# The weight splitting of a one-layer language model tower, reordered between ScalarE, VectorE and GpSimd

## The diff under test

The second and fourth wqk chunks are rounded by halves: ScalarE the query half, VectorE the key half; the second chunk is loaded as two transfers. The low part of the third chunk's query half goes from GpSimd to VectorE, and that of the first chunk's wo half too. TensorE does the third chunk's first two terms before x and the third before the convolution. VectorE's list has the spos split behind the fourth chunk's low part, and the wo low parts in other places. ScalarE rounds the last v/o chunk before the second selection's copy, and TensorE multiplies the last v/o chunk before the second ext product.

```diff
@@ -165,6 +165,7 @@
         fb_loaded = sem("fb_loaded")
         fw_loaded = sem("fw_loaded")
         q0_loaded = sem("q0_loaded")
+        q1_loaded = sem("q1_loaded")
         qk_loaded = [sem(f"qk_loaded{c}") for c in range(NT)]
         vo_loaded = [sem(f"vo_loaded{c}") for c in range(NT)]
         stored = sem("stored")
@@ -173,7 +174,7 @@
         warm_ready = sem("warm_ready")
         small_split = sem("small_split")
 
-        wk0_hi_ready = sem("wk0_hi_ready")
+        wk_hi_ready = sem("wk_hi_ready")
         gather_issued = sem("gather_issued")
         wqk_hi_ready = sem("wqk_hi_ready")
         wk_lo_ready = sem("wk_lo_ready")
@@ -272,7 +273,8 @@
 
             sp.dma_start(raw_qk[:, 0, 0, :], wqk[0:P, 0, :]).then_inc(q0_loaded, 16)
             sp.dma_start(idx[:, :], x_idx).then_inc(idx_loaded, 16)
-            pair(raw_qk, wqk, 1, qk_loaded)
+            sp.dma_start(raw_qk[:, 1, 0, :], wqk[P:2 * P, 0, :]).then_inc(q1_loaded, 16)
+            sp.dma_start(raw_qk[:, 1, 1, :], wqk[P:2 * P, 1, :]).then_inc(qk_loaded[1], 16)
             for a in range(2):
                 sp.dma_start(raw_qk[:, 2, a, :], wqk[2 * P:3 * P, a, :]).then_inc(qk_loaded[2], 16)
             sp.dma_start(pos_sb[:, :, :], pos.rearrange("(j p) e -> p j e", p=P)).then_inc(pos_loaded, 16)
@@ -286,7 +288,7 @@
             sp.dma_start(gam[:, :], gamma).then_inc(affine_loaded, 16)
             sp.dma_start(bet[:, :], beta).then_inc(affine_loaded, 16)
             sp.wait_ge(wk_lo_ready, NT)
-            sp.wait_ge(wq_late_lo_ready, 2)
+            sp.wait_ge(wq_late_lo_ready, 1)
             sp.dma_start(raw_f[:, :, :], ffn_w.rearrange("(c p) n -> p c n", p=P)).then_inc(fw_loaded, 16)
             sp.dma_start(fb_bc[:, :], ffn_b.rearrange("(a n) -> a n", a=1).to_broadcast([P, T]))\
               .then_inc(fb_loaded, 16)
@@ -417,10 +419,8 @@
             constants()
             gather()
             pool.wait_ge(xs_ready, NT)
-            wq_late_lo_part(2)
             tok_h()
             wq_late_lo_part(3)
-            wvo_lo_part(0, 1)
             wvo_lo_part(0, 0)
             wvo_lo_part(1, 0)
             wvo_lo_part(2, 0)
@@ -458,10 +458,10 @@
                 act.wait_ge(loaded[c], 2 * 16 if loaded is qk_loaded and c == 2 else 16)
                 copy(hi[:, c, :, :], raw[:, c, :, :]).then_inc(ready, 1)
 
-            def wq0_hi():
-
-                act.wait_ge(q0_loaded, 16)
-                copy(wqk_hi[:, 0, 0, :], raw_qk[:, 0, 0, :]).then_inc(wqk_hi_ready, 1)
+            def wq_hi(c, loaded):
+
+                act.wait_ge(loaded, 16)
+                copy(wqk_hi[:, c, 0, :], raw_qk[:, c, 0, :]).then_inc(wqk_hi_ready, 1)
 
             def tok_exp_rows(n, src):
                 act.wait_ge(tok_max, n + 1)
@@ -576,22 +576,22 @@
                 copy(f[:, i, :], o_bank[i][:, :], scale=fxs[:, i:i + 1]).then_inc(second_scaled, 1)
 
             act.dma_start(raw_qk[:, 0, 1, :], wqk[0:P, 1, :]).then_inc(qk_loaded[0], 16)
-            wq0_hi()
-            weight_hi(raw_qk, wqk_hi, 1, qk_loaded, wqk_hi_ready)
+            wq_hi(0, q0_loaded)
+            wq_hi(1, q1_loaded)
             weight_hi(raw_qk, wqk_hi, 2, qk_loaded, wqk_hi_ready)
             tok_x()
             tok_exp_rows(0, xs)
             act.wait_ge(conv_loaded, 3 * 16)
             tok_conv()
-            weight_hi(raw_qk, wqk_hi, 3, qk_loaded, wqk_hi_ready)
+            wq_hi(3, qk_loaded[3])
             tok_sel(0)
             weight_hi(raw_vo, wvo_hi, 0, vo_loaded, wvo_hi_ready)
             weight_hi(raw_vo, wvo_hi, 1, vo_loaded, wvo_hi_ready)
             tok_exp_rows(1, tok[0][:, :].rearrange("p (j e) -> p j e", j=NT))
             tok_ext(0)
             weight_hi(raw_vo, wvo_hi, 2, vo_loaded, wvo_hi_ready)
+            weight_hi(raw_vo, wvo_hi, 3, vo_loaded, wvo_hi_ready)
             tok_sel(1)
-            weight_hi(raw_vo, wvo_hi, 3, vo_loaded, wvo_hi_ready)
             for n in range(NT):
                 qk_hi_part(n)
             tok_ext(1)
@@ -708,12 +708,10 @@
                         pe.wait_ge(wqk_hi_ready, c + 1)
                     elif n == 1:
                         pe.wait_ge(wk_lo_ready, c + 1)
-                    elif c < 2:
+                    else:
                         pe.wait_ge(wq_lo_ready, c + 1)
-                    else:
-                        pe.wait_ge(wq_late_lo_ready, c - 1)
-                    if c == 0 and n == 0:
-                        pe.wait_ge(wk0_hi_ready, 1)
+                    if n == 0 and c != 2:
+                        pe.wait_ge(wk_hi_ready, (1, 2, 2, 3)[c])
                     for j in range(NT):
                         pe.matmul(acc[j][:, :], l[:, c, 0, cols(j)], r[:, c, 1, :],
                                   start=(c == 0 and n == 0), stop=False)
@@ -721,7 +719,7 @@
             def qk_last(tiles):
 
                 c = NT - 1
-                pe.wait_ge(wq_late_lo_ready, 2)
+                pe.wait_ge(wq_late_lo_ready, 1)
                 for j in tiles:
                     pe.matmul(acc[j][:, :], wqk_lo[:, c, 0, cols(j)], wqk_hi[:, c, 1, :], start=False, stop=True)\
                       .then_inc(qk_ps, 1)
@@ -737,9 +735,9 @@
                 for k, (n, j) in enumerate(order):
                     l, r = ((wvo_hi, wvo_hi), (wvo_hi, wvo_lo), (wvo_lo, wvo_hi))[n]
                     if pair == 0 and n == 1:
-                        pe.wait_ge(wo_lo_ready if c else wvo_lo_ready, c if c else 1)
+                        pe.wait_ge(wo_lo_ready, c + 1)
                     if pair == 0 and n == 2:
-                        pe.wait_ge(wvo_lo_ready, c + 2)
+                        pe.wait_ge(wvo_lo_ready, c + 1)
                     if pair == 1 and c == 0 and n == 0:
                         pe.wait_ge(qk_lo_ready, QK_ORDER.index(j) + 1)
                     ins = pe.matmul(vo_bank[j][:, :], l[:, c, 0, cols(j)], r[:, c, 1, :],
@@ -869,12 +867,11 @@
             warm_up()
             qk_terms(0, (0, 1, 2))
             qk_terms(1, (0, 1, 2))
-            qk_terms(2, (0,))
+            qk_terms(2, (0, 1))
             pe.wait_ge(consts, 9)
             tok_x()
-            qk_terms(2, (1,))
+            qk_terms(2, (2,))
             tok_conv()
-            qk_terms(2, (2,))
             tok_sel(0)
             tok_conv_t()
             qk_terms(3, (0, 1))
@@ -884,8 +881,8 @@
             vo_chunk(0, 1)
             tok_sel(1)
             vo_chunk(0, 2)
+            vo_chunk(0, 3)
             tok_ext(1)
-            vo_chunk(0, 3)
             vo_chunk(1, 0)
             z_t(0)
             vo_chunk(1, 1)
@@ -951,12 +948,12 @@
                 dve.wait_ge(small_split, 5)
                 sub(spos_lo[:, :, :], spos_f[:, :, :], spos_hi[:, :, :]).then_inc(small_split, 1)
 
-            def wk0_hi():
-                dve.wait_ge(qk_loaded[0], 16)
-                dve.tensor_copy(wqk_hi[:, 0, 1, :], raw_qk[:, 0, 1, :]).then_inc(wk0_hi_ready, 1)
+            def wk_hi(c):
+                dve.wait_ge(qk_loaded[c], 16)
+                dve.tensor_copy(wqk_hi[:, c, 1, :], raw_qk[:, c, 1, :]).then_inc(wk_hi_ready, 1)
 
             def wk_lo_part(c):
-                dve.wait_ge(wk0_hi_ready if c == 0 else wqk_hi_ready, c + 1)
+                dve.wait_ge(*((wqk_hi_ready, 3) if c == 2 else (wk_hi_ready, (1, 2, 2, 3)[c])))
                 sub(wqk_lo[:, c, 1, :], raw_qk[:, c, 1, :], wqk_hi[:, c, 1, :]).then_inc(wk_lo_ready, 1)
 
             def wq_lo_part(c):
@@ -1188,32 +1185,36 @@
 
             dve.memset(q_t[:, 0, 0:P], 1.0).then_inc(warm_ready, 1)
             constant_parts()
-            wk0_hi()
+            wk_hi(0)
             wk_lo_part(0)
             dve.wait_ge(gather_issued, 1)
             wq_lo_part(0)
+            wk_hi(1)
             wk_lo_part(1)
             wq_lo_part(1)
             wk_lo_part(2)
+            wq_lo_part(2)
             conv_parts()
             tok_xs()
             tok_x_lo()
+            tok_softmax(0)
+            wk_hi(3)
+            wk_lo_part(3)
             spos_parts()
-            tok_softmax(0)
+            tok_sel_lo(0)
+            tok_conv_max()
+            wo_lo_part(0)
             h_statistics(1, 0)
             h_means(1, 0)
-            wk_lo_part(3)
-            tok_sel_lo(0)
-            tok_conv_max()
             h_statistics(2, 2)
             wo_lo_part(1)
             tok_softmax(1)
+            wo_lo_part(2)
             h_statistics(3, 1)
-            wo_lo_part(2)
+            wo_lo_part(3)
             tok_sel_lo(1)
             h_means(3, 1)
             h_means(3, 2)
-            wo_lo_part(3)
             qk_lo_part(0)
             qk_lo_part(1)
             normalise(0)
```

## What the kernel has to compute

```python
x = emb_table[sequences] * sqrt(128) + positional_encoding       # (512, 128), transposed
y0 = concat([x, einsum('bjt,jk->bkt', softmax(x), spos0)])
y1 = concat([xc, einsum('bjt,jk->bkt', softmax(xc), spos1)])     # xc = conv(x)
h  = concat([y0, y1], axis=1)                                    # (512, 512)
h  = h + attn(layernorm(h))     # q, k, v from qkv; out @ o_proj; + residual
h  = h + ffn(layernorm(h))      # int8 weights and rows
```

## Baseline

| | |
|---|---|
| median of 3 runs | 91.43 us (90.78 to 91.92) |
| the profiled execution | 90.88 us, span 89.1 us on its slowest core |
| spans of the 8 cores | 88.2 to 89.1 us |
| TensorE busy | 79.6 us (89%) |
| VectorE busy | 63.8 us (72%) |
| GpSimd busy | 49.9 us (56%) |
| ScalarE busy | 43.2 us (49%) |
| TensorE busy, 14.0 to 23.3 us | 9.30 of 9.30 us |
| TensorE busy, 23.3 to 31.5 us | 7.46 of 8.20 us |
| TensorE busy, 31.5 to 39.0 us | 7.50 of 7.50 us |

### One profiled run, no edit

One profiled execution on the slowest core, in us unless ns is written; L12 is line 12 of the kernel. 1 busy time (PEld: TensorE's weight loads), 2 busy tenths in 40 slices (PEclk: granted clock), 3 DMA queues, 4 the chain that ended last, 5 costly groups with the idle time before them and its releaser, 6 DMA issues.

```text
span 89.1 us, 1323 instructions; the slowest of 8 cores (88.2 to 89.1 us)
## 1 busy us (share of the span) xinstructions
PE 79.6 (89%) x452; PEld 64.1 (72%) x452; DVE 63.8 (72%) x123; ACT 43.2 (49%) x93; POOL 49.9 (56%) x75
## 2 busy tenths in 40 slices
PE   5936899999998899999999999999999999998700
PEld 5923786877766587887799989889999767863500
DVE  0152658989386778998999299888657737889860
ACT  4021433685887908876082202440368548558200
POOL 5007844619977978889800610079953602677850
PEclk9999999999999999999999999999999999999985
DMA  1988926989979700000000000000000000030045
GB/s 39 264 179 239 284 73 147 280 219 309 248 177 263 144 1 4 0 4 4 7 0 0 0 0 0 0 0 7 0 0 0 0 0 0 3 115 0 0 166 187
DMA packets 4358, 7.49 MB, mean 84 GB/s; under 512 B 960, under 2 KB 1984, under 8 KB 4352
## 3 DMA queue, kind: packets, MB, share of 16 engines
q1 hardware_dynamic: 3792, 6.63, 28.1%
q10 hardware_dynamic: 432, 0.52, 1.9%
q0 software_dynamic: 128, 0.26, 1.3%
HBM read 6.36 MB, written 1.05 MB: 83 GB/s over the span
## 4 chain that ended last, share of the span: by engine, by line
PE 57%; DMA 18%; POOL 6%; ACT 6%; issue 5%; DVE 2%; SPq 1%; DVEq 0%; POOLq 0%
PE acc L648 13%; PE acc L768 13%; DMA raw_vo<-in_wvo 9%; PE acc L745 6%; PE tr L794 6%; DMA idx<-in_x_idx 5%; POOL wvo_lo L342 4%; DMA xs<-in_emb,idx 3%; PE acc L865 3%; PE tok L794 3%; PE acc L821 3%; PE acc L813 3%; PE acc L814 3%; ACT wvo_hi L455 2%; PE tok L757 2%
## 5 line engine op out<-in xcount | busy, mean ns | idle before, releaser
L455 ACT ACTIVATE wqk_hi<-acc 128x512 fp32r<-128x512 f32 x8 | 4.8, 599 | 12.9 <-PE acc L648 6.5
L648 PE MATMUL acc<-zt_hi,qk_hi 128*128 128x256 f32 x32 | 9.2, 286 | 0.0
L648 PE MATMUL acc<-zt_lo,qk_hi 128*128 128x256 f32 x32 | 9.0, 281 | 0.0
L648 PE MATMUL acc<-zt_hi,qk_lo 128*128 128x256 f32 x32 | 9.0, 281 | 0.0
L342 POOL TENSOR_TENSOR wvo_lo<-raw_vo,wvo_hi 128x512 fp32r<-128x512 f32 x5 | 7.8, 1587 | 1.2 <-ACT wvo_hi L455 1.1
L321 POOL DMA_INDIRECT xs<-in_emb,idx x4 | 4.7, 1175 | 5.4 <-DMA idx<-in_x_idx 4.7
L933 DVE TENSOR_TENSOR wqk_lo<-acc,wqk_hi 128x512 fp32r<-128x512 f32 x8 | 5.4, 679 | 3.2 <-ACT wqk_hi L455 3.1
L510 ACT ACTIVATE zt<-tok,bet,gam 128x128 f32<-128x128 f32 x16 | 6.1, 472 | 2.5 <-PE tok L757 2.5
L455 ACT ACTIVATE wqk_hi<-raw_qk 128x1024 fp32r<-128x1024 f32 (+1 forms) x4 | 3.8, 950 | 6.8 <-DMA raw_qk<-in_wqk 6.8
L382 POOL TENSOR_SCALAR raw_qk<-raw_qk 128x512 f32<-128x512 f32 x4 | 3.2, 791 | 6.8 <-issue 6.8
L933 DVE TENSOR_TENSOR wqk_lo<-raw_qk,wqk_hi 128x512 fp32r<-128x512 f32 x6 | 4.1, 691 | 3.5 <-POOL issued L325 1.7
(11 more groups left out here) (187 smaller groups left out, 247.1 us busy)
## 6 DMA issues: line engine op xcount, KB each, us to landing
raw_vo<-in_wvo SPq DMA_DIRECT2D x4, 512.0 KB, 8.9
raw_qk<-in_wqk SPq DMA_DIRECT2D x2, 512.0 KB, 5.9
raw_qk<-in_ffn_w SPq DMA_DIRECT2D x1, 1024.0 KB, 9.1
raw_qk<-in_wqk SPq DMA_DIRECT2D x3, 256.0 KB, 6.7
out<-raw_vo SPq DMA_DIRECT2D x3, 256.0 KB, 2.2
raw_qk<-in_wqk ACTq DMA_DIRECT2D x1, 256.0 KB, 4.8
pos_sb<-in_pos SPq DMA_DIRECT2D x1, 256.0 KB, 8.7
fb_bc<-in_ffn_b SPq DMA_DIRECT2D x1, 256.0 KB, 9.5
```

Source lines behind the costliest of these rows:

```text
L455: return act.activation(dst, src, ACT.Copy, **kw)
L648: ins = pe.matmul(out_ap, l, r, start=(n == 0), stop=(n == len(terms) - 1))
```

## A guess before measuring

TensorE was taken to bound the reordered stage. The end's -0.5 + 0.7 = +0.2 us, with up to 0.4 us taken back at the second z tile, summed to 0 to -0.2 us: 91.3 us, range 90.4 to 92.2.

## On the chip

The kernel now needs 0.6% less time.

The changed kernel took 90.72 us, the kernel before 91.27 us (medians of 20 runs each). The ratio is 0.994 with a 95% interval of 0.9915 to 0.9964, so it is faster, by 0.55 us as estimated from the medians. In the profiled execution the slowest core's span went from 89.1 to 88.7 us, the median of the eight cores' spans from 88.75 to 88.05 us.

What follows compares the result with a forecast made beforehand.

Steps and rivals of the forecast that it cites:

- The range and the verdict: Whole kernel: 91.3 us, range 90.4 to 92.2; within 2% at 0.89, faster by over 2% at 0.06.
- The direction: Whole kernel: the terms sum to 0 to -0.2 us, the stages after the reordered one unchanged.
- The end of the stage: Last v/o chunks: GpSimd's gap closes, -0.5 us; second ext product comes behind the chain, +0.7 us; together +0.2 us.
- The second chunk by halves: Second query chunk's rounding: halves bring nothing, because its first product already starts behind the first chunk's last one.
- The waits of TensorE before 31.5 us: Reordered stage: 1.0 us for the first query chunk's low part, which stays, and 0.7 us for GpSimd's wvo low parts.
- x some 0.7 us later, with 0.3 us idle on TensorE: x stage: VectorE's 0.69 us low part goes ahead of x; the term moved ahead fills most, 0.3 us idle allowed.
- The softmax's transposes within 0.2 us of 18.73 us: Softmax: delayed less than x, since the spos split, low part 1.42 us, moves behind; transposes start within 0.2 us of 18.73.
- The spos split could be slow again and cost at the first ext product: First ext product: a cost can come back there if the spos split is slow again; no size given.
- The wait for the second z tile, up to 0.4 us back: Second z tile: LayerNorm constants, behind GpSimd's chain, come 0.5 us sooner and take back up to 0.4 us of wait.
- The rival, VectorE delaying two places by 1 us each, 93.4 us: Ext product and vo terms: VectorE's extra work delays each by 1 us, 93.4 us; slower by over 2% given 0.05.

Runs made afterwards that it cites:

- the third chunk as before: Changed kernel with the third chunk's query low part back on GpSimd, its second term behind x, its third behind the convolution: 90.66 us, ratio 0.9939 (0.9901 to 0.9978).

## Afterwards

### Why the prediction was right on the time and wrong on where it came from

The main cause of the 0.55 us is the reordering at the end of the v/o product (wv by wo): ScalarE rounds the last v/o chunk before it copies the second selection, VectorE splits it before it splits that selection, and TensorE multiplies it before the second ext product. With this reordering alone the old kernel took 90.79 us, ratio 0.9959 (0.9932 to 0.9986). With it alone undone, the changed kernel took 91.19 us, ratio 1.001 (0.9972 to 1.0048). The three lists were moved together; that ScalarE's rounding is the part that counts is read from the traces. On core 0 GpSimd stood idle for 1.31 us ahead of its last low part and waited for that rounding, and with the reordering alone the gap was gone. With the reordering and the low part of wo that moved from GpSimd to VectorE, the old kernel took 90.41 us, ratio 0.991 (0.9872 to 0.9948). That the moved part adds to the gain is not shown, as the intervals overlap.

- **The range and the verdict** (91.3 us, 90.4 to 92.2, within 2%) held: 90.72 us. The direction, 0 to 0.2 us faster, was right, and the measured gain was 0.55 us, partly for another reason.
- **The end of the stage, forecast at -0.5 + 0.7 = +0.2 us, is the step that was mis-sized.** The -0.5 us is the gap between GpSimd's last two low parts, read on the slowest core, 7, and it was taken for all cores. On core 7 it held: GpSimd's last low part ended 0.6 us sooner, the ext product that came behind it cost 0.69 us, and the second pair of banks started 0.06 us later. The chain of that core came from the load of the second v/o chunk, which landed at 22.5 us in both kernels. On five of the eight cores the gap was 1.31 to 1.53 us. On core 0, for example, the chain before was GpSimd's own list; the change took the gap and one subtraction out of it, and TensorE was released 2.1 us sooner. Over the eight cores the stage from the first v/o matmul to the second pair went from 8.34 to 7.51 us in the median, -0.83 us where +0.2 us was expected. In the 35 executions of the kernel before each of the eight cores was the slowest in some, so core 7 does not set the median time.
- **The work moved off GpSimd** was given no price. By itself it is worth little: with the end reordering undone the stage took 8.11 us instead of 8.34 us, and the time did not move. Behind the reordering the stage took 7.69 us with the reordering alone and 7.54 us with the one wo low part moved as well; in the time this difference is not clear of noise.
- **The second chunk by halves was said to bring nothing, because its first product already starts behind the first chunk's last one.** That reason held on core 7 but not on cores 0, 2 and 4, where TensorE waited 1.15, 0.89 and 1.03 us for that chunk's rounding before the change. After it, cores 5 and 7 waited 0.57 and 0.86 us. With the end reordering undone, all of the early part together gave a ratio of 1.001, so no gain came of it in the time. No run took the halves alone.
- **The waits of TensorE before 31.5 us, said to be 1.0 and 0.7 us with the rest nearly full:** on the same core TensorE also waited 1.5 us for the first chunk's rounding. The change leaves that chunk's loads and rounding as they were.
- **x some 0.7 us later, with 0.3 us idle on TensorE:** the idle was 0.37 us on core 7, and x started 0.97 us later there. Of this some 0.6 us is the subtraction (0.69 us alone, two in 1.29 us), and 0.43 us is the third chunk's rounding, which followed a later load (11.37 instead of 10.94 us). In the median over the cores x started 0.36 us later. The size was about right, but the forecast's sum leaves the 0.3 us out.
- **The softmax's transposes within 0.2 us of 18.73 us:** they came at 18.97 us on core 7, 0.04 us outside, and 0.14 us sooner than before in the median. The cost behind them was missed. Before, four matmuls of the third chunk stood between the convolution and these transposes and covered ScalarE's copy of the convolution (0.69 us). The change puts them before the convolution, so the convolution's transposes wait for the copy: 0.80 us behind the softmax's instead of 0.49 us, and 0.43 us with the third chunk as before. In the median v/o started 0.26 us later, on core 7 0.53 us, which the start of x accounts for in part.
- **The spos split could be slow again and cost at the first ext product:** its low part took 0.42 or 0.43 us instead of 1.42 us on every core. But on core 1 its rounding took 1.39 us instead of 0.28 us, and TensorE waited 0.54 us at the first ext product. So this came on one core of eight.
- **The wait for the second z tile, up to 0.4 us back:** from the first z tile's transposes to the second's it went from 1.96 to 1.82 us in the median, so 0.14 us came back. The whole second pair became 0.20 us shorter.
- **The rival, VectorE delaying two places by 1 us each, 93.4 us,** did not come at that size. VectorE did delay TensorE: by 0.14 to 0.28 us at the last v/o chunk on six cores, and by the 0.54 us on core 1.

### What to carry to other kernels

Read the chain on several cores before a term is sized: here the slowest core's and three others' came from a transfer, and the other four's from an engine's list with a 1.3 us hole in it. Relief for an engine brought nothing here as long as the engine waited for its last input (ratio 1.001), so first bring that input forward, then see whether there is work to take away. Before a filler is moved ahead of an operation, look at what it covered behind it.

### What the runs showed of the hardware

Subtractions of the same shape take very different times when VectorE and GpSimd overlap. The timeline of the changed kernel, core 7:

```profile
21.76 1.29 POOL L344 TENSOR_TENSOR wvo_lo<-raw_vo,wvo_hi 128x512 fp32r<-128x512 f32 x1
21.98 1.63 DVE L930 TENSOR_TENSOR wvo_lo<-raw_vo,wvo_hi 128x512 fp32r<-128x512 f32 x1
...
26.46 0.69 DVE L930 TENSOR_TENSOR wvo_lo<-raw_vo,wvo_hi 128x512 fp32r<-128x512 f32 x1
```

The same VectorE operation took 1.63 us when it started behind GpSimd's, and 0.69 us at 26.46 us, just ahead of GpSimd's. The slow one ended at 23.61 us, 0.56 us after GpSimd's (23.05 us), as if it had stood still until GpSimd was done. Over the eight cores of the kernel before and of the changed one, 34 such VectorE subtractions started inside one of GpSimd's, and 31 of them ended 0.55 or 0.56 us after it, whether they took 0.82 or 1.74 us. GpSimd's, when it started second, took 1.8 us instead of 1.29 us (before, at 26.52 and 28.82 us, each 0.05 us behind a VectorE subtraction). The spos split fits: 1.42 us while GpSimd was adding x (16.29 to 17.59 us), 0.42 us in the changed kernel. The Trainium skill, SBUF — State Buffer, section "Who interferes with whom", says that a VectorE instruction with two SBUF inputs contends with a GpSimd instruction that reads SBUF, and that the order of issue decides which one blocks. This trace agrees, with 1.63 against 0.69 us.

A rounding copy with a single input was held up as well. The timeline of the changed kernel on core 1:

```profile
19.23 1.37 POOL L332 TENSOR_TENSOR wqk_lo<-raw_qk,wqk_hi 128x512 fp32r<-128x512 f32 x1 [1.69 <-ACT wqk_hi L455]
...
19.36 1.39 DVE L947 CAST spos_hi<-spos_f 128x256 fp32r<-128x256 f32 x1
20.79 0.42 DVE L930 TENSOR_TENSOR spos_lo<-spos_f,spos_hi 128x256 fp32r<-128x256 f32 x1
...
21.87 0.50 PE L648 MATMUL tok<-sel_hi,spos_hi 128*128 128x512 f32 x1 [0.54 <-DVE sel_lo L930]
```

It started 0.13 us behind GpSimd's subtraction and took 1.39 us; on the other seven cores the same copy took 0.28 or 0.29 us.
